# Expert blocks of 32 rows instead of 64: four blocks to a slot, on four column tiles of TensorE

## The diff under test

Blocks have 32 rows, so at most 1024/32 + 7 = 39 blocks are needed, and 10 slots of four blocks are worked through. Each block of a slot has 32 of TensorE's columns. The first still reads its weights in place. Those of the second and third are copied by VectorE and those of the fourth by ScalarE; both copies of a matrix have the same double buffering and the same waits as before. The staging buffers grow: `wst0` from 1,024 to 3,072 columns, and `ln3`, idle in this stage, holds ScalarE's. `cmp`, the scratch of the block counting, moves into `lnT`; its operations grow from 128 to 256 and from 192 to 320 columns. GpSimd's fills of the counting tables (now 32 and 40 of them, before 16 and 24) move from its start to behind `base(0)`. ScalarE's order of work in a slot is new.

```diff
--- before.py
+++ after.py
@@ -25,9 +25,10 @@
 TOPK = max(1, int(N * 0.3))
 ROUNDS = -(-TOPK // 8)
 E, I = 8, 512
-BR = P // 2
+PER = 4
+BR = P // PER
 BLOCKS = T * P // BR + E - 1
-SLOTS = -(-BLOCKS // 2)
+SLOTS = -(-BLOCKS // PER)
 RANKS = T * P // BR
 HEADS, HK, QD, R = 16, 128, 192, 64
 PAIRS = HEADS // 2
@@ -127,17 +128,17 @@
         onehot = sb("onehot", [P, T, E], BF16)
         eminus = sb("eminus", [P, E])
         kslot = sb("kslot", [P, RANKS])
-        slotno = sb("slotno", [P, 2 * SLOTS])
+        slotno = sb("slotno", [P, PER * SLOTS])
         below = sb("below", [P, E, E])
-        cmp = sb("cmp", [P, 2 * SLOTS * E])
+        cmp = lnT[:, 1, 0:PER * SLOTS * E]
         nslots = sb("nslots", [P, E])
         offs = sb("offs", [P, E])
         ends = sb("ends", [P, E])
         place = sb("place", [P, T, E])
         posf = sb("posf", [P, T])
         pos = sb("pos", [P, T], U32)
-        slot_f = sb("slot_f", [P, 2 * SLOTS])
-        slot_e = sb("slot_e", [P, 2 * SLOTS], I32)
+        slot_f = sb("slot_f", [P, PER * SLOTS])
+        slot_e = sb("slot_e", [P, PER * SLOTS], I32)
 
         xs = ln_sb[:, 0:3, :]
         silu_g = ln_sb[:, 3:7, :].rearrange("p (b c) m -> p b (c m)", b=2)
@@ -146,11 +147,14 @@
         hidT = bufA[:, :].rearrange("p (b m) -> p b m", b=2)
         ys = bufB[:, 0:512].rearrange("p (b m) -> p b m", b=2)
 
-        wst0 = sb("wst0", [P, 1024])
-        wst = [[wst0[:, 0:512], wst0[:, 512:1024]], [lnT[:, 0, 512:1024], bufB[:, 512:1024]]]
+        wst0 = sb("wst0", [P, 3, 1024])
 
         probs = ln_sb[:, :, :].rearrange("p (b g) m -> p b g m", b=2)
         ln3 = sb("ln3", [P, T, D])
+        wst3 = ln3[:, :, :].rearrange("p (u t) m -> p u (t m)", u=2)
+
+        wst = [[[wst0[:, 0, :]], [wst0[:, 1, :]], [wst3[:, 0, :]]],
+               [[wst0[:, 2, :]], [lnT[:, 0, 512:1024], bufB[:, 512:1024]], [wst3[:, 1, :]]]]
         nmax = sb("nmax", [P, 2, 4])
         psums = sb("psums", [P, 2, 4])
         rsum = sb("rsum", [P, 2, 4])
...
@@ -333,10 +337,6 @@
                 if e:
                     pool.memset(below[:, e, 0:e], 1.0)
                 pool.memset(below[:, e, e:E], 0.0)
-            for k in range(RANKS):
-                pool.memset(kslot[:, k:k + 1], float(BR * k))
-            for s in range(2 * SLOTS):
-                pool.memset(slotno[:, s:s + 1], float(s))
             pool.memset(zero[:, :], 0.0).then_inc(S["masks_ok"], 1)
 
             pool.wait_ge(S["ctx_in"], 16)
@@ -368,6 +368,11 @@
                     pool.tensor_tensor(x_sb[:, t, :], x_sb[:, t, :], ln_sb[:, t, :], ALU.add).then_inc(S["base_ok"], 1)
 
             base(0)
+            for k in range(RANKS):
+                pool.memset(kslot[:, k:k + 1], float(BR * k))
+            for s in range(PER * SLOTS):
+                ins = pool.memset(slotno[:, s:s + 1], float(s))
+            ins.then_inc(S["counts_ok"], 1)
             for b in range(B):
                 if b + 1 < B:
                     base(b + 1)
@@ -506,17 +511,60 @@
                 act.copy(ys[:, s % 2, :], ps[6][:, 0:D]).then_inc(S["ys_ok"], 1)
 
 
+            fourth = {}
+
+            def stage(buffer, s, w):
+                if s not in fourth:
+                    fourth[s] = act.value_load(slot_e[0:1, PER * s + 3:PER * s + 4], min_val=0, max_val=E - 1)
+                act.copy(wst[buffer][2][0], w[:, bass.ds(fourth[s], 1)].rearrange("p a c i -> p (a c i)")).then_inc(S["wst3_ok"], 1)
+
+
+            def stage_gate(s):
+                if s == 1:
+                    act.wait_ge(S["gate_ps"], 1)
+                elif s >= 2:
+                    act.wait_ge(S["up_ps"], s)
+                stage((s + 1) % 2 if s else 0, s, gate_sb)
+
+            def stage_up(s):
+                if s == 1:
+                    act.wait_ge(S["up_ps"], 1)
+                elif s >= 2:
+                    act.wait_ge(S["y_ps"], s - 1)
+                stage(s % 2 if s else 1, s, up_sb)
+
+            def stage_down(s):
+                if s == SLOTS - 1:
+                    act.wait_ge(S["up_ps"], SLOTS)
+                else:
+                    act.wait_ge(S["gate_ps"], s + 2)
+                stage(s % 2, s, down_sb)
+
+            act.wait_ge(S["slot_ok"], 1)
+            act.wait_ge(S["gate_in"], 16)
+            act.wait_ge(S["up_in"], 16)
+            act.wait_ge(S["down_in"], 32)
+            stage_gate(0)
+            stage_up(0)
             act.wait_ge(S["scat_out"], 16 * T)
             tokens_T(0)
-            for s in range(SLOTS + 1):
-                if s >= 1:
-                    hidden_T(s - 1)
+            tokens_T(1)
+            stage_gate(1)
+            silu(0)
+            for s in range(1, SLOTS + 1):
+                if s >= 2:
+                    y_out(s - 2)
+                if s < SLOTS:
+                    stage_up(s)
+                hidden_T(s - 1)
                 if s + 1 < SLOTS:
                     tokens_T(s + 1)
+                stage_down(s - 1)
                 if s < SLOTS:
                     silu(s)
-                if s >= 1:
-                    y_out(s - 1)
+                if s + 1 < SLOTS:
+                    stage_gate(s + 1)
+            y_out(SLOTS - 1)
 
             act.activation(spare[:, :], neghalf[:, 0:1], ACT.Exp)
             for b in range(B):
@@ -708,6 +756,7 @@
 
             dve.wait_ge(S["route_ok"], B)
             dve.wait_ge(S["masks_ok"], 1)
+            dve.wait_ge(S["counts_ok"], 1)
 
             def te(a):
                 return a.unsqueeze(2).to_broadcast([P, T, E])
@@ -724,7 +773,7 @@
             dve.wait_ge(S["rank_ps"], 1)
             ek = cmp[:, 0:E * RANKS].rearrange("p (a b) -> p a b", a=E)
             ee = cmp[:, 0:E * E].rearrange("p (a b) -> p a b", a=E)
-            se = cmp[:, :].rearrange("p (s e) -> p s e", s=2 * SLOTS)
+            se = cmp[:, :].rearrange("p (s e) -> p s e", s=PER * SLOTS)
             link(dve, "dve_step", n, dve.tensor_tensor(ek, ps[4][:, T * E:(T + 1) * E].unsqueeze(2).to_broadcast([P, E, RANKS]),
                                                        kslot[:, :].unsqueeze(1).to_broadcast([P, E, RANKS]), ALU.is_gt))
             link(dve, "dve_step", n, dve.tensor_reduce(nslots[:, :], ek, AX, ALU.add))
@@ -738,26 +787,26 @@
             link(dve, "dve_step", n, dve.tensor_reduce(posf[:, :], place[:, :, :], AX, ALU.add))
             dve.tensor_copy(pos[:, :], posf[:, :]).then_inc(S["pos_ok"], 1)
 
-            link(dve, "dve_step", n, dve.tensor_tensor(se, ends[:, :].unsqueeze(1).to_broadcast([P, 2 * SLOTS, E]),
-                                                       slotno[:, :].unsqueeze(2).to_broadcast([P, 2 * SLOTS, E]), ALU.is_le))
+            link(dve, "dve_step", n, dve.tensor_tensor(se, ends[:, :].unsqueeze(1).to_broadcast([P, PER * SLOTS, E]),
+                                                       slotno[:, :].unsqueeze(2).to_broadcast([P, PER * SLOTS, E]), ALU.is_le))
             link(dve, "dve_step", n, dve.tensor_reduce(slot_f[:, :], se, AX, ALU.add))
             dve.tensor_scalar(slot_e[:, :], slot_f[:, :], float(E - 1), None, ALU.min).then_inc(S["slot_ok"], 1)
 
 
             dve.wait_ge(S["scat_out"], 16 * T)
 
-            second = {}
-
-            def expert_weights(s, w):
-
-                if s not in second:
-                    second[s] = dve.value_load(slot_e[0:1, 2 * s + 1:2 * s + 2], min_val=0, max_val=E - 1)
-                return w[:, bass.ds(second[s], 1)].rearrange("p a c i -> p (a c i)").rearrange("p (h m) -> p h m", h=2)
-
-            def stage(buffer, weights):
-
-                for h in range(2):
-                    ins = dve.tensor_copy(wst[buffer][h], weights[:, h, :])
+            expert = {}
+
+            def stage(buffer, s, w):
+
+                for k in (1, 2):
+                    if (s, k) not in expert:
+                        expert[s, k] = dve.value_load(slot_e[0:1, PER * s + k:PER * s + k + 1], min_val=0, max_val=E - 1)
+                    weights = w[:, bass.ds(expert[s, k], 1)].rearrange("p a c i -> p (a c i)")
+                    parts = wst[buffer][k - 1]
+                    size = 1024 // len(parts)
+                    for h, part in enumerate(parts):
+                        ins = dve.tensor_copy(part, weights[:, h * size:(h + 1) * size])
                 ins.then_inc(S["wst_ok"], 1)
 
 
@@ -766,21 +815,21 @@
                     dve.wait_ge(S["gate_ps"], 1)
                 elif s >= 2:
                     dve.wait_ge(S["up_ps"], s)
-                stage((s + 1) % 2 if s else 0, expert_weights(s, gate_sb))
+                stage((s + 1) % 2 if s else 0, s, gate_sb)
 
             def stage_up(s):
                 if s == 1:
                     dve.wait_ge(S["up_ps"], 1)
                 elif s >= 2:
                     dve.wait_ge(S["y_ps"], s - 1)
-                stage(s % 2 if s else 1, expert_weights(s, up_sb))
+                stage(s % 2 if s else 1, s, up_sb)
 
             def stage_down(s):
                 if s == SLOTS - 1:
```

(35 more changed lines are left out.)

## The computation

```python
def _L0_ffn_ref(hidden_states, router_w, gate_w, up_w, down_w):
    H, I, E = (256, 512, 8)
    x = hidden_states.reshape(-1, hidden_shape[-1])
    route = jax.nn.sigmoid(x @ router_w)
    max_ind = jnp.argmax(route, axis=1)
    max_prob = jnp.take_along_axis(route, max_ind[:, None], axis=1)
    out = jnp.zeros_like(x)
    for e in range(num_experts):
        mask = (max_ind == e)[:, None]
        h = jax.nn.silu(x @ gate_w[e]) * (x @ up_w[e])
        out = out + jnp.where(mask, h @ down_w[e], 0.0)
    out = out * max_prob
    return out.reshape(hidden_shape)

x = x + _L0_ffn_ref(_layernorm(x, axis=-1), L0_ffn_router_w, L0_ffn_gate_w, L0_ffn_up_w, L0_ffn_down_w)
```

## Baseline

| what | us |
|---|---|
| time before, median of 3 runs | 503.4 (501.82 to 503.95) |
| the profiled execution's own time | 503.0 |
| its span in the trace | 501.5 |
| TensorE matmul busy over the span | 416.5 (83%) |
| VectorE busy over the span | 343.8 (69%) |
| ScalarE busy over the span | 248.9 (50%) |
| GpSimd busy over the span | 152.6 (30%) |

### One profiled run, no edit

The page is one execution under the profiler, slowest core; times in us unless marked ns, Lnnn a source line. Parts: engine busy times, 40 slices in busy tenths (PEclk is TensorE's granted clock), DMA queues, the critical chain, the costliest instruction groups (busy, mean ns, idle before and its releaser), DMA issues.

```text
span 501.5 us, 7796 instructions
## 1 busy us (share of the span) xinstructions
PE 416.5 (83%) x2562; PEld 282.7 (56%) x2566; DVE 343.8 (69%) x854; ACT 248.9 (50%) x653; POOL 152.6 (30%) x246
## 2 busy tenths in 40 slices
PE   5878833219999991679999999999999999889974
PEld 2476623103444440556777777777777776666742
DVE  3999997314444433657777888888888885658774
ACT  3456710102222321016756666666666666657883
POOL 6956421230000005445333334444433331101100
PEclk9999975559999996789999999999999999999996
DMA  6973669740111103700000000000000000000001
GB/s 207 310 204 133 247 216 357 231 143 12 43 45 51 33 23 94 252 0 2 0 1 2 0 2 1 1 1 1 2 1 1 1 1 1 2 0 1 23 25 38
DMA packets 33478, 33.95 MB, mean 68 GB/s; under 512 B 10656, under 2 KB 28320, under 8 KB 33184
## 3 DMA queue, kind: packets, MB, share of 16 engines
q1 hardware_dynamic: 32672, 31.37, 19.7%
q0 software_dynamic: 768, 2.10, 1.2%
HBM read 28.22 MB, written 5.24 MB: 67 GB/s over the span
## 4 chain that ended last, share of the span: by engine, by line
PE 67%; DVE 20%; DMA 4%; issue 3%; ACT 3%; POOL 2%; SPq 0%; DVEq 0%; ACTq 0%; POOLq 0%
PE psum L1186 16%; PE psum L1122 13%; PE psum L1209 7%; PE psum L1198 6%; PE psum L1231 6%; DVE big L662 6%; PE psum L1219 5%; PE psum L1257 5%; DVE m L655 5%; PE psum L1327 2%; DMA big<-moe_out,pos 2%; PE psum L1144 1%; POOL moe_in L380 1%; PE psum L1336 1%; DVE stats L636 1%
## 5 line engine op out<-in xcount | busy, mean ns | idle before, releaser
L1186 PE MATMUL psum<-lnT,a_all 128*128 128x256 f32 x384 | 96.0, 402 | 5.8 <-DVE big L834 5.1
L1186 PEld LDWEIGHTS psum<-lnT,a_all 128*128 128x128 f32 x384 | 73.4, 198 | 27.2 <-issue 14.9
L834 DVE TENSOR_TENSOR big<-psum,rope_sb 128x768 f32<-128x768 f32 x64 | 58.2, 951 | 40.3 <-PE psum L1186 34.6
L399 POOL TENSOR_TENSOR big<-big 64x512 f32<-64x512 f32 x32 | 40.5, 1264 | 121.2 <-DVE big L834 121.1
L539 ACT ACTIVATE ln_sb<-psum,nmax 128x256 f32<-128x256 f32 x128 | 60.1, 481 | 16.5 <-DVE nmax L842 16.5
L851 DVE TENSOR_SCALAR ln_sb<-ln_sb,rsum 128x256 f32<-128x256 f32 x128 | 63.0, 551 | 1.1
L551 ACT COPY big<-psum 128x512 f32<-128x512 f32 x64 | 34.4, 589 | 43.4 <-PE psum L1219 43.4
L842 DVE TENSOR_REDUCE nmax<-psum 128x2 f32<-128x512 f32 x64 | 41.2, 685 | 5.8 <-PE psum L1209 5.5
L1122 PE MATMUL psum<-big,lnT 128*64 x96 | 44.9, 612 | 0.0
L400 POOL TENSOR_TENSOR big<-big 64x512 f32<-64x512 f32 x32 | 40.6, 1269 | 1.9
L1209 PE MATMUL psum<-kvrT,big 64*128 64x256 f32 x256 | 36.3, 402 | 0.5 <-ACT big L530 0.5
(11 more groups left out here) (191 smaller groups left out, 781.5 us busy)
## 6 DMA issues: line engine op xcount, KB each, us to landing
big<-in_L_ffn_gate_w_dram SPq DMA_DIRECT2D x1, 4096.0 KB, 14.8
big<-in_L_ffn_up_w_dram SPq DMA_DIRECT2D x1, 4096.0 KB, 14.3
big<-in_L_ffn_down_w_dram SPq DMA_DIRECT2D x2, 2048.0 KB, 8.5
big<-in_L_xattn_Wq_dram SPq DMA_DIRECT2D x1, 2048.0 KB, 13.2
big<-in_L_xattn_Wo_dram SPq DMA_DIRECT2D x1, 2048.0 KB, 10.3
big<-in_L_xattn_w_kc_q_dram SPq DMA_DIRECT2D x1, 1536.0 KB, 17.9
moe_in<-zero SPq DMA_DIRECT2D x1, 1536.0 KB, 6.7
ln_sb<-moe_in SPq DMA_DIRECT2D x12, 128.0 KB, 2.2
```

Source lines behind the costliest of these rows:

```text
L834: ins = dve.tensor_tensor(prod[:, s % 2, at, :], q, rope_sb[:, k], ALU.mult)
L1186: mm = pe.matmul(ps[j // 2][:, (j % 2) * N:(j % 2 + 1) * N], a_all[:, p, c, at:at + P], lnT[:, c, b * N:(b + 1) * N], start=(c == 0), stop ...
```

## Expected

The prediction took TensorE's back-to-back expert slots as the limit: 503.4 - 12.2 (two slots less) + 1.0 (stalls) + 0.3 (longer tables) = 492.5 us, between 489.5 and 499.5 us.

## Timing with the edit

Faster: a run takes 1.5% less time than it did.

| | us |
|---|---|
| before, median of 4 runs | 503.47 (501.82 to 503.95) |
| after, median of 4 runs | 495.17 (494.08 to 497.95) |
| ratio after to before | 0.9846, 95% interval 0.9824 to 0.9869 |

The account below looks back on a forecast made before the run.

Parts of the forecast that it names:

- TensorE bounds the stage and a slot is worth its pitch: Expert stage, 111 to 188 us: TensorE runs slots back to back, 6.11 us each; ten instead of twelve give 12.2 us less.
- Four tiles run side by side as two do: TensorE's passes in a slot: four 32-column tiles start together, so a slot still takes 6.11 us and ten 61.1 us.
- the tiles might go as two pairs in turn: Rival in TensorE's passes: 5.1 us a slot paid twice, ten slots 112 us, about 542 us; chance of slower 0.10.
- The stall on a slot: Before down, whose weights are copied after gate ends: 0.1 us a slot, 1 us in all, up to 3 if 0.3 each.
- A VectorE copy of 1,024 columns: VectorE's staging in a slot: twelve halves at 0.42 us and the 0.69 us product make 5.8 of 6.11 us.
- ScalarE's added copies fit: ScalarE's work in a slot: three added copies of 1.0 us each, with its four old ones 4.9 us, fit.
- Longer counting tables: Block counting ahead of the scatter: longer tables of block numbers add about 0.3 us.
- GpSimd's moved fills cost nothing: GpSimd's fills of the counting tables, moved: short and falling where it has slack, so no term in the sum.

## Review

### Why the prediction was right in direction and range, and where its sum was off

The main cause of the outcome: two of the twelve expert slots, 6.10 us each, are gone, because four 32-column tiles run a pass in the time of two 64-column tiles (passes start 0.43 us apart in both). About a third of that gain is given back: each slot is 0.33 us longer, 3.0 us in all, because VectorE's copy of down's weights for two blocks ends too late, and the last slot is 1.06 us longer because it waits for a copy on ScalarE. The kernel went from 503.47 to 495.17 us, ratio 0.9846 (0.9824 to 0.9869). The prediction said 492.5 us, between 489.5 and 499.5 us; it was 2.7 us low, mostly by a stall that it put 2.0 us too small and by 1.06 us in the last slot that it didn't see. Below, the pitch is the time from one slot to the next.

- **TensorE bounds the stage and a slot is worth its pitch of 6.1 us (12.2 us for two): right.** The kernel before, with ten of its twelve slots worked through, took 490.34 us, ratio 0.9746 (0.9720 to 0.9773), which is 12.8 us.
- **Four tiles run side by side as two do: right.** Their passes start within 0.02 us of each other and the next ones 0.43 us later, as with two tiles. With one copy in all, which three of the tiles read, the four-tile kernel had a pitch of 6.09 us and took 490.6 us. That the tiles might go as two pairs in turn, at about 542 us, would have needed a pitch of about 11 us. The Trainium skill says on its page "TensorEngine Tiling (Array Packing)", section "Key Properties", that different tiles can load weights and multiply in parallel; the trace agrees, for both instructions.
- **The stall on a slot was put at 0.1 us, 1 us in all: mis-sized; this is the step that failed.** It measured 0.33 us on a slot (pitch 6.43 us against 6.10 us), 3.0 us over the nine pitches. The prediction had named the place, down's weights, which may be copied only while up runs (1.72 us), and had allowed for up to 0.3 us a slot, 3 us in all, which its range covers. Its copy was too long, up to 1.7 us, and the 0.1 us that it added left next to nothing for the hand-overs between the engines. From gate's last pass to the first copy are 0.20 us, the copies take 1.29 to 1.36 us, and from their end to TensorE's first weight load are 0.35 us: 0.20 + 1.36 + 0.35 = 1.91 us after gate's last pass has ended, which itself ends 0.16 us after up's first has started. Together 2.07 us stand against 1.72 us: 0.35 us too late. With VectorE copying one block instead of two the gap was gone, the pitch 6.09 us and the time 492.7 us, ratio 0.9800 (0.9765 to 0.9835).
- **A VectorE copy of 1,024 columns was taken as two of 512, up to 0.84 us: too long.** It took 692 ns, where 512 columns took 423 ns: 269 ns for the second half. The Trainium skill says on "VectorE: DVE Perf Modes", in the section on the TRN2 errata, that an instruction that reads SBUF pays a fixed latency whatever its size. The trace agrees: 692 - 2 x 269 leaves 154 ns that don't depend on the columns. This erred to the slow side, and still the stall came out larger than forecast, so the hand-overs were the part that mattered.
- **ScalarE's added copies fit: right in a full slot, missed in the last one and the first.** A copy took 1,048 ns for the estimated 1.0 us. Without any of ScalarE's copies the pitch was still 6.35 us. But in the last slot TensorE has nothing left to do beside them: ScalarE copies down's weights only behind its copy of the last hidden transposes (177.93 to 178.99 us), though up had ended at 174.76 us, and TensorE waits. The end of the stage takes 4.80 us for 3.74 us; without ScalarE's copies it took 3.79 us. The prediction looked at sums of busy time for a slot and not at ScalarE's order in the last one. That is 1.06 us that no term held. In the first slot the product waits another 0.18 us for a silu that stands behind a ScalarE copy; taking that copy out gave nothing back there, as VectorE's two copies hold the product as well.
- **Longer counting tables, 0.3 us ahead of the scatter: right.** The two operations that grew ahead of the scatter take 0.42 us each for 0.29 us, as the timeline of VectorE has them: 0.26 us.

```profile
93.18 0.42 DVE L777 TENSOR_TENSOR lnT<-psum,kslot 128x256 f32<-128x256 f32 x1 [0.69 <-PE psum L1138]
93.64 0.42 DVE L779 TENSOR_REDUCE nslots<-lnT 128x8 f32<-128x256 f32 x1
```

- **GpSimd's moved fills cost nothing: consistent with the traces.** The same VectorE instruction, the last of the top-k's ahead of the counting, starts at 80.46 us in the kernel before and at 80.80 us in the changed one, at 80.71 us with unmoved fills and ten slots, and at 80.58 to 81.33 us in three other kernels with moved fills. From it to the counting's matmuls it is 12.00 us in both kernels. No run isolated the fills.

The sum with measured terms: -12.2 + 3.0 + 1.06 + 0.26 + 0.18 = -7.7 us, with a gain of 6.6 to 8.9 us measured. What stays open: without ScalarE's copies the kernel was 2.0 us (medians) to 3.6 us (ratios) faster than with them, and its trace explains 1.8 us, which the intervals of the ratios allow; and whether the clock's later rise in the first slot, 0.78 us between the two profiles, comes with the four tiles.

### What to carry to other kernels

Where one engine must copy between two events of another, add the two hand-overs to the copy before comparing with the window: here 0.20 us on the way out and 0.35 us back made 1.91 us of a copy of 1.36 us, in a window of which 1.56 us (1.72 - 0.16) were left, and so a stall on every slot, while the engine's busy sum per slot looked fine. Work that hides in the middle of a pipeline is exposed in its last round, so read an in-order engine's list for the last round by itself. And more blocks on narrower tiles save whole slots in full only as far as the other engines can supply the weights: here 4.1 of 12.2 us went to that supply.

### What the runs showed of the hardware

- TensorE's 32-bit matmuls on four 128 x 32 tiles start within 0.02 us of each other and keep the 0.43 us spacing of 512 columns (0.22 us of 256), the same as on two 128 x 64 tiles; the weight load of a tile takes 0.11 us for 32 columns.
- A second semaphore wait ahead of a matmul goes with 0.1 us more from VectorE's end to TensorE's weight load (0.35 against 0.24 us), though ScalarE, which it waits for, had ended 0.3 us earlier. Only its removal together with ScalarE's copies was tried.
- VectorE copies a further 512 32-bit columns inside SBUF in 269 ns, and 1,024 in 692 ns; ScalarE needs 1,048 ns for 1,024.
- TensorE's clock rose from 1.2 to 2.4 GHz at different passes of the first slot, though each kernel has the same sequence of passes there: during the third and the fourth in two kernels with two tiles, during the fifth (three kernels) and the seventh (one) with four. From gate's first pass to up's last that makes 4.24 to 5.68 us, a spread of 1.4 us that lies between single profiles; whether it is chance or comes with the tiles, no run separates.
